# Raw rows loaded in halves, latents turned one product later, and transposes of the probabilities grouped, in a gated cross-attention block

**Profile.** How to read it: one execution, slowest core, us unless ns; L and a number is a source line. 1 busy time by engine, 2 the same in 40 slices (tenths; PEclk the granted TensorE clock), 3 DMA queues, 4 the chain that set the end, 5 groups by cost and what they waited for, 6 DMA issues and landing times.

```text
span 1794.4 us, 26253 instructions
## 1 busy us (share of the span) xinstructions
PE 1712.7 (95%) x9312; PEld 1513.2 (84%) x9312; DVE 1160.0 (65%) x2074; ACT 890.3 (50%) x1655; POOL 729.6 (41%) x584
## 2 busy tenths in 40 slices
PE   7998898999999998999999999999998999999996
PEld 6787777678888868899999999999997889999994
DVE  6777776677777741666666666666666664455646
ACT  4444443445444431566666666666655654434321
POOL 1443343233434320566666666666655551000000
PEclk9999999999999999999999999999999999999999
DMA  4556667735556655244434444444343555655522
GB/s 188 160 169 187 203 190 209 222 109 176 153 176 159 156 191 170 86 127 121 122 122 122 122 127 127 127 127 123 120 144 120 192 196 171 220 201 212 186 102 65
DMA packets 215318, 278.13 MB, mean 155 GB/s; under 512 B 51620, under 2 KB 187620, under 8 KB 209684
## 3 DMA queue, kind: packets, MB, share of 16 engines
q1 hardware_dynamic: 214612, 269.90, 48.6%
q10 hardware_dynamic: 576, 6.55, 1.0%
HBM read 189.77 MB, written 86.64 MB: 154 GB/s over the span
## 4 chain that ended last, share of the span: by engine, by line
PE 77%; DVE 8%; DMA 5%; issue 4%; ACT 4%; POOL 1%; SPq 1%; DVEq 0%; ACTq 0%; POOLq 0%
PE bank L757 23%; PE bank L759 22%; PE bank L758 22%; PE bank L895 5%; PE bank L862 2%; DMA kvr<-ctxT 1%; DVE a_lo L1444 1%; PE bank L791 1%; DMA kvr<-xnT_d 1%; POOL rk L699 1%; DVE mx L1654 1%; PE bank L1047 1%; DMA at_raw<-at_d 1%; DMA kT<-kT_d 1%; DVE wo_lo L1674 1%
## 5 line engine op out<-in xcount | busy, mean ns | idle before, releaser
L739 POOL TENSOR_SCALAR pr<-pr,rr 100x461 f32<-100x461 f32 x256 | 383.4, 1504 | 304.6 <-DVE rr L1669 304.6
L757 PE MATMUL bank<-w_hi,a_hi 128*128 128x512 f32 (+1 forms) x856 | 344.1, 402 | 24.4 <-ACT cb L1170 12.7
L759 PE MATMUL bank<-w_hi,a_lo 128*128 128x512 f32 (+1 forms) x856 | 337.1, 394 | 0.0
L758 PE MATMUL bank<-w_lo,a_hi 128*128 128x512 f32 (+1 forms) x856 | 336.8, 393 | 0.0
L1297 ACT ACTIVATE pr<-bank,nm,rq 100x461 f32<-100x461 f32 x256 | 188.8, 737 | 114.3 <-DVE nm L1660 109.6
L1654 DVE TENSOR_REDUCE mx<-bank 100x1 f32<-100x461 f32 x256 | 160.3, 626 | 98.7 <-PE bank L759 97.5
L757 PEld LDWEIGHTS bank<-w_hi,a_hi 128*128 128x128 f32 (+1 forms) x856 | 159.2, 186 | 66.1 <-ACT cb L1170 16.3
L757 PE MATMUL bank<-xT_hi,wq_hi 128*128 128x400 f32 x512 | 202.7, 396 | 7.2 <-issue 7.2
L759 PEld LDWEIGHTS bank<-w_hi,a_lo 128*128 128x128 f32 (+1 forms) x856 | 159.1, 186 | 38.8
L757 PE MATMUL bank<-at_hi,wo_hi 128*128 128x400 f32 x512 | 183.2, 358 | 6.6 <-DVE at_lo L1685 3.8
L758 PEld LDWEIGHTS bank<-w_lo,a_hi 128*128 128x128 f32 (+1 forms) x856 | 159.6, 186 | 35.2
(11 more groups left out here) (133 smaller groups left out, 3497.0 us busy)
## 6 DMA issues: line engine op xcount, KB each, us to landing
wo_raw<-Wo SPq DMA_DIRECT2D x32, 1024.0 KB, 5.0
kT_d<-kst SPq DMA_DIRECT2D x56, 512.0 KB, 5.0
v_d<-vst SPq DMA_DIRECT2D x56, 512.0 KB
at_raw<-at_d SPq DMA_DIRECT2D x32, 800.0 KB, 7.3
kT<-kT_d SPq DMA_DIRECT2D x64, 361.0 KB, 4.6
kvr<-ctxT SPq DMA_DIRECT2D x21, 1024.0 KB, 7.7
wq_raw<-Wq SPq DMA_DIRECT2D x32, 512.0 KB, 6.0
vv<-v_d SPq DMA_DIRECT2D x64, 240.0 KB
```

The lines of the kernel that those rows point to most:

```text
L739: pool.tensor_scalar(pr[0:NQ, u % 2, i], pr[0:NQ, u % 2, i], rr[0:NQ, i:i + 1], None, ALU.mult).then_inc(p_done, 1)
L757: pe.matmul(o, lh, rh, start=start, stop=False, skip_group_check=more)
L758: pe.matmul(o, lh, rl, start=False, stop=False, skip_group_check=more)
L759: return pe.matmul(o, ll, rh, start=False, stop=stop, skip_group_check=more)
```

**Timings so far.**

| | before |
|---|---|
| time, median of 3 (lowest to highest) | 1796.39 us (1794.64 to 1796.64) |
| the profiled execution's own time | 1796.19 us |
| its span in the profile | 1794.4 us |
| TensorE busy | 1712.7 us, 95% |
| VectorE, ScalarE, GpSimd busy | 1160.0, 890.3, 729.6 us |
| TensorE busy from 0 to 700 us (stage 1) | 656.99 us |
| TensorE busy from 830 to 1300 us (slots of stage 2) | 470.00 us |

**Task.**

```python
# x: 8 x 100 x 1024 (latents), ctx: 8 x 361 x 1024; 32 query heads, 8 key/value heads, head size 128
xn = layernorm(x)
kv = concatenate([ctx, xn], axis=1)                   # 461 rows a sequence
q, k, v = heads(xn @ Wq), heads(kv @ Wk), heads(kv @ Wv)
q, k = rms_norm(q, q_norm_w), rms_norm(k, k_norm_w)
probs = softmax(q k^T / sqrt(128))                    # 4 query heads share one key/value head
x = x + tanh(g_xattn) * ((probs v) @ Wo)
y = layernorm(x)
x = x + tanh(g_ffn) * low_rank_experts(y)             # top 2 of 8, rank 16
```

**Modification.** The two row halves m = 0 and 1 of a step's raw rows get a load and a semaphore each: the first is issued at P5 (it was P4, both in one), the second at P4. Where a step holds latents, each half waits for the stored latents that it reads itself. The latents are turned before P3 (it was P4), copied at P2 of the next step (P3) and given their high part at P5 (P2). The two loads of all turned latents for the queries (`load_xT`) are issued at the last step's P6 and P7 (P5 and P3). In `slot`, tiles 0 and 1 of the probabilities are turned back to back, tiles 2 and 3 likewise, with the query squares right behind; `values(u - 1, 1)` follows the last scores.

```diff
-        kv_in = [sem("kv_in0"), sem("kv_in1")]
-        kv_first = sem("kv_first")
+        kv_in = [[sem(f"kv_in{s}_{m}") for m in range(2)] for s in range(2)]
...
-            def load_kv(k):
+            def load_kv(k, m):
...
                 if k - 2 in PLAIN:
-                    sp.wait_ge(a_lo_done, OIDX[k - 2, Q[3]] + 1)
+                    sp.wait_ge(a_lo_done, OIDX[k - 2, Q[2 * m + 1]] + 1)
                 elif k > 2:
-                    sp.wait_ge(a_lo_done, OIDX[k - 2, P4] + 1)
-                    sp.wait_ge(s_sum, 4 * winograd_steps(k - 2))
+                    sp.wait_ge(a_lo_done, OIDX[k - 2, P4 if m else P2] + 1)
+                    sp.wait_ge(s_sum, 4 * winograd_steps(k - 2) - 2 * m)
                 if t < MIXED:
-                    sp.dma_start(kvr[:, s].rearrange("p m c k -> p m (c k)"),
-                                 ctxT[:, :, C * P * t:C * P * (t + 1)]).then_inc(kv_in[s], 16)
+                    sp.dma_start(kvr[:, s, m].rearrange("p c k -> p (c k)"),
+                                 ctxT[:, m, C * P * t:C * P * (t + 1)]).then_inc(kv_in[s][m], 16)
                     return
...
                 if k < NT:
-                    last = TB + min(TB - 1, (lat + n - c0 - 1) // NQ)
+                    last = m * TB + min(TB - 1, (lat + n - c0 - 1) // NQ)
                     for i in range(2):
                         sp.wait_ge(x_stored[i], 48 * ((last - i) // 2 + 1))
...
+                if o in (P5, Q[3]) and 1 <= k and k + 2 < STEPS:
+                    load_kv(k + 2, 0)
                 if o in (P4, Q[3]) and 1 <= k and k + 2 < STEPS:
-                    load_kv(k + 2)
+                    load_kv(k + 2, 1)
...
-                pool.wait_ge(kv_in[k % 2], kv_need(k))
+                for m in range(2):
+                    pool.wait_ge(kv_in[k % 2][m], kv_need(k))
...
-                if o == P4 and 0 <= k - 1 - X0 < B:
+                if o == P3 and 0 <= k - 1 - X0 < B:
                     turn_latents(k - 1 - X0)
...
                 scores(u, 0)
                 if u >= 1:
                     turn_probs(u - 1, 0)
+                    turn_probs(u - 1, 1)
                 c_(0)
                 scores(u, 1)
-                if u >= 1:
-                    turn_probs(u - 1, 1)
                 c_(1)
                 if u >= 1:
                     values(u - 1, 0)
                 scores(u, 2)
                 if u >= 1:
                     turn_probs(u - 1, 2)
+                    turn_probs(u - 1, 3)
+                if u + AHEAD - 1 < 2 * H:
+                    squares(u + AHEAD - 1)
                 c_(2)
+                scores(u, 3)
                 if u >= 1:
                     values(u - 1, 1)
-                scores(u, 3)
-                if u >= 1:
-                    turn_probs(u - 1, 3)
                 c_(3)
                 if u >= 1:
                     values(u - 1, 2)
                 c_(4)
-                if u + AHEAD - 1 < 2 * H:
-                    squares(u + AHEAD - 1)
                 c_(5)
...
-                if k == 0 and i < 2:
-                    act.wait_ge(kv_first, 16)
-                elif k in PLAIN or o in (P1, P2, P4):
-                    act.wait_ge(kv_in[k % 2], kv_need(k))
+                if o in (P1, P2, Q[0], Q[1]):
+                    act.wait_ge(kv_in[k % 2][0], kv_need(k))
+                elif o in (P4, Q[2], Q[3]):
+                    act.wait_ge(kv_in[k % 2][1], kv_need(k))
...
-                if o == P3 and 0 <= k - 1 - X0 < B:
-                    latents_raw(k - 1 - X0)
                 if o == P2 and 0 <= k - 2 - X0 < B:
+                    latents_raw(k - 2 - X0)
+                if o == P5 and 0 <= k - 2 - X0 < B:
                     latents_hi(k - 2 - X0)
...
-                if (k, o) == (STEPS - 1, P5):
+                if (k, o) == (STEPS - 1, P6):
                     act.wait_ge(prod_done, POS[STEPS - 1, P2] + 1)
...
-                if j == PRODUCTS - 1:
+                if (k, o) == (STEPS - 1, P7):
                     act.wait_ge(prod_done, POS[STEPS - 1, P5] + 1)
                     load_xT(1)
```

More of the change, by code:

```diff
@@ L378, in build @@
         block = ctx.enter_context(nc.Block())
-        def kv_loads(k):
-            t = k % NT
-            return 1 if t < MIXED else 4 if t == MIXED else 2
         def kv_need(k):
-            return 16 * sum(kv_loads(n) for n in range(k % 2, k + 1, 2))
+            return 16 * sum(1 + (n % NT == MIXED) for n in range(k % 2, k + 1, 2))
         def a_src(i):
@@ L460, in load_kv @@
                 if k < NT:
-                    last = TB + min(TB - 1, (lat + n - c0 - 1) // NQ)
+                    last = m * TB + min(TB - 1, (lat + n - c0 - 1) // NQ)
                     for i in range(2):
                         sp.wait_ge(x_stored[i], 48 * ((last - i) // 2 + 1))
[L464 to L469, removed]
+                if c0:
+                    sp.dma_start(kvr[:, s, m, :, 0:c0],
+                                 ctxT[:, m, C * P * t:].rearrange("p (c k) -> p c k", c=C)).then_inc(kv_in[s][m], 16)
+                sp.dma_start(kvr[:, s, m, :, c0:n],
+                             xnT_d[:, :, m * TW + lat:m * TW + lat + n - c0]).then_inc(kv_in[s][m], 16)
             def store_k(k, m):
@@ L500, in _ @@
             sp.dma_start(wr[:, 0, 0:2], Wkv[0, 0][:, 0:2]).then_inc(wr_first, 16)
-            sp.dma_start(kvr[:, 0, 0].rearrange("p c k -> p (c k)"), ctxT[:, 0, 0:C * P]).then_inc(kv_first, 16)
+            sp.dma_start(kvr[:, 0, 0].rearrange("p c k -> p (c k)"), ctxT[:, 0, 0:C * P]).then_inc(kv_in[0][0], 16)
             sp.dma_start(wr[:, 0, 2:KC], Wkv[0, 0][:, 2:KC]).then_inc(wr_in[0], 16)
             sp.dma_start(wr[:, 1], Wkv[0, 1]).then_inc(wr_in[1], 16)
-            sp.dma_start(kvr[:, 0, 1].rearrange("p c k -> p (c k)"), ctxT[:, 1, 0:C * P]).then_inc(kv_in[0], 16)
+            sp.dma_start(kvr[:, 0, 1].rearrange("p c k -> p (c k)"), ctxT[:, 1, 0:C * P]).then_inc(kv_in[0][1], 16)
             for i in range(2, 4):
                 sp.dma_start(wr[:, i], Wkv[0, i]).then_inc(wr_in[i], 16)
-            load_kv(1)
+            for m in range(2):
+                load_kv(1, m)
             sp.dma_start(qkw[:], vecs).then_inc(consts_in, 16)
             sp.dma_start(rowc[:], rows).then_inc(consts_in, 16)
-            load_kv(2)
+            for m in range(2):
+                load_kv(2, m)
             def at_product(j):
```

**Effect.** The kernel now needs 2.6% less time.

The changed kernel takes 1750.07 us (1748.85 to 1751.20, 4 runs), against 1796.52 us before in runs beside it: a ratio of 0.974, with a 95% interval of 0.9724 to 0.9756. It is 46.45 us faster. The forecast was 1776 us, 20 us faster, with a range that ended at 1763 us.

What follows compares the result with a forecast made beforehand. TensorE was taken to bound the kernel, busy 95% of the span. Terms of 7 (latents), 6 (halves), 4 (query loads) and 3 us (slots) summed to 20 us off, giving 1776 us, range 1763 to 1788 us.

Steps and rivals of the forecast that it cites:

- The step that failed: Stage 1: halves take 6 us off TensorE's 12.7 us of waits for ScalarE's copy of P6, from three waits of 6.5 us.
- the other waits for this copy: Stage 1: TensorE's waits for the copy of P6 beyond the three between 245 and 320 us; left, nothing taken off.
- The latents' step: Stage 1: turning latents one product later puts about 2.7 us of matmuls before seven waits, 7.9 us in all; 7 us off.
- The queries' loads: Start of the queries: loads of turned latents start one and two products earlier; 4 us off two waits of 7.2 us together.
- The slots: Slots: grouping transposes leaves two slow passages of five, at most 14 us in about 55 slots; 3 us taken off.
- the prediction's bound of 14 us: Slots: the most that grouping could save, 3 x 0.085 us in each of about 55 slots.
- The way to a slower end: Slots: tile 3 stalls for tile 1's bank, 0.5 us in 54 slots, 27 us, about 1803 us; chance of slower 0.05.

**Why the prediction was right in direction and too small.**

**The main cause: raw rows that came as one load with one wait, issued behind the latents' stores, held up ScalarE in eight steps of stage 1.** ScalarE runs in order, so while it stood at that load (45.6 us in eight waits) its copy of P6 could not run, and TensorE waited 12.7 us for the copy. With the raw rows in halves alone the kernel took 1775.4 us instead of 1796.9 us, 21.4 of the change's 46.45 us, and TensorE's waits for the copy were gone; with the latents alone moved they grew to 17.2 us. With both halves issued where the whole load had been, each with its own wait, the kernel took 1775.8 us and TensorE had none of these waits, so it was the waiting for the whole that cost TensorE time, and not the place behind the stores by itself. The Trainium skill, page "TensorE: Matmul & The Clock Gate", section "Architectural detail: the array is 16× 32×32, not 1× 128×128", says that ScalarE's and VectorE's queues are strictly first in, first out. The trace agrees: an operand waited 6.87 us for rows that it needed, and the copy of P6, which did not need them, came three instructions later.

**The step that failed** is the one that took 6 of the 12.7 us of waits for the copy of P6 and left "the other waits for this copy". All 12.7 us went. The prediction tied three of the eight waits to a load, because the chain showed a load of latents there. The other five, 6.2 us, were waits for the same kind of load, of context rows: ScalarE's own list of waits has exactly eight that end with raw rows, five of context and three of latents. The list of TensorE's waits names only the last link, the copy; the question of what had kept ScalarE was not put for the five.

**The price of a wait was mis-sized.** The forecast took 13 us off stage 1, all of it listed idle time, and put shorter busy time at nothing. Stage 1 shrank by 30.7 us, of which 20.0 us are idle time and 10.7 us are shorter busy time for the same matmuls. Two things explain most of the latter, by estimate. TensorE's timeline of the kernel before, around one wait:

```profile
158.86 0.39 PE L759 MATMUL bank<-w_hi,a_lo 128*128 128x512 f32 x1
162.09 0.50 PE L757 MATMUL bank<-w_hi,a_hi 128*128 128x512 f32 x1 [2.84 <-ACT cb L1170]
162.43 0.47 PE L758 MATMUL bank<-w_lo,a_hi 128*128 128x512 f32 x1
162.69 0.63 PE L759 MATMUL bank<-w_hi,a_lo 128*128 128x512 f32 x1
163.12 0.63 PE L757 MATMUL bank<-w_hi,a_hi 128*128 128x512 f32 x1
```

First, starts that are otherwise 0.23 us apart are 3.23 us and then 0.34 us apart around this wait: 3.11 us are lost where 2.84 us are listed. With 15 such waits for copies and latents, some 0.27 us each is an estimate of 4 us. Second, the matmuls behind it start 0.42 us apart, and the windows of that stretch show the granted clock at half (1.2 of 2.4 GHz):

```profile
163.00:166.00 3.00, 3.00 (x8) 2.35 (x8) 2.18 (x4) 0.65 (x2) 1.90 (x3) 0.50 0.35 124
```

The trace before has three such stretches of 3.4 us in stage 1, each behind one of the three longest waits for the copy (2.7 to 2.8 us); at half pace they cost about 1.7 us each, 5.1 us (an estimate). With the halves alone, and after the whole change, none of the three is left. A fourth stretch of 3.4 us, at 16 to 19 us, follows a wait of 1.9 us for weights; with the halves alone a stretch of this length is still there, and after the whole change it is gone, for a reason that no run shows. Together this is an estimate of 4 + 5.1 + 1.7 = 10.8 us, against 10.7 us measured. The Trainium skill, page "TensorE: Matmul & The Clock Gate", section "Part 1: The HAM clock gate (the "warmup" mystery)", says that "the default state is throttled, and activity releases the throttle"; the trace agrees, with 0.50 behind a wait of 2.84 us and 1.00 from 166 to 170 us, behind matmuls without a gap.

**The latents' step was right, though it holds only together with the loads.** The forecast took 7 us for turning the latents one product later; the waits for normalised latents, 7.9 us, are all gone. But with the latents moved alone stage 1 fell by only 3.0 us, as the waits for the copy of P6 grew by 4.5 us; behind the halves they are worth about 6 us, an estimate.

**The queries' loads were right in kind, 4 us forecast, 9.1 us measured.** Issuing the loads of the turned latents one and two products earlier took both waits at the start of the queries, 7.2 us, down to 0.5 us, and the time from the last matmul of stage 1 to the first scores fell from 57.2 to 48.1 us; with these loads moved alone it fell to 48.9 us and the kernel took 1788.1 us. The forecast took only 4 of the 7.2 us, and left out the clock: a stretch of 6.8 us at half clock, which began within the wait of 4.9 us, is gone, and TensorE is busy 2.3 us less there.

**The slots were right in kind, 3 us forecast, 6.1 us measured.** With the new order of the slots alone, two tiles turned back to back, the kernel took 1791.9 us against 1796.9 us. The timeline of TensorE in one slot after:

```profile
1001.12 0.91 PE L895 MATMUL bank<-ident,pr 100*121 100x100 f32 x8
1001.81 0.43 PE L757 MATMUL bank<-xT_hi,wq_hi 128*128 128x400 f32 x1
1002.08 0.34 PE L758 MATMUL bank<-xT_lo,wq_hi 128*128 128x400 f32 x1
...
1004.81 0.85 PE L895 MATMUL bank<-ident,pr 100*120 100x100 f32 x8
1005.49 0.79 PE L862 MATMUL bank<-ones,sq 128*100 128x2 f32 x8
1006.14 0.43 PE L757 MATMUL bank<-xT_hi,wq_hi 128*128 128x400 f32 x1
```

In place of five groups a slot, four of transposes and one of squares, there are two. Counted to the start of the next product, they take a little longer, 0.69 + 1.33 = 2.02 us against 0.34 + 0.28 + 0.29 + 0.29 + 0.65 = 1.85 us for the five before. The second matmul behind a group starts 0.27 us after the first, against 0.18 to 0.19 us elsewhere, some 0.085 us late, and three groups fewer give back 3 x 0.085 = 0.26 us. That leaves 0.09 us, an estimate from one slot of each kernel, and the measured 6.1 us in about 55 slots are 0.11 us. So the prediction's bound of 14 us was cut, as it said, by the transposes' own pace, but by 8 us and not by 11.

**The way to a slower end did not happen.** The prediction feared that tile 3, turned right behind tile 2, would wait for VectorE to free its bank. The transposes wait only for GpSimd's probabilities, 3.6 us in 7 waits before and after, and TensorE's waits for VectorE's low parts of the probabilities are 7.4 us before and after.

**What to carry to other kernels.**

When a list of waits names an in-order engine, ask that engine's own list what it was standing at: the work that came last may be an innocent instruction behind a blocked one, and all its waits may have one cause. Give operands that are needed at different times a load and a wait each, above all where one of them depends on a late store and the first use does not. Price a wait of a pipelined engine above its listed idle time, by the refilling behind it and by the clock that it may lose, and expect a small fix to give back its gain while a longer wait still sets the pace of the same step.

**What was not expected of the hardware.**

The granted clock of TensorE fell to half behind waits of only 2.7 to 2.8 us, within a stage in which TensorE was busy 94% of the time. Loading 1,024 KB as two halves of 512 KB with a wait each cut ScalarE's longest wait for context rows from 6.9 to 3.4 us, and for rows of latents from 7.5 to 3.7 us, with both halves issued behind the three stores as before. And eight transposes in a row delayed the next matmul by 0.69 us, more than two groups of four did apart (0.34 + 0.28 us): by the estimate above, grouping them paid only through the matmuls behind them.
